# Subtracting run maxima on VectorE for six slots of eight and on TensorE for two, with the fences loaded in two parts and the zeroing moved into the loop

## The chip, the cores and the metric

The kernel runs on one core of a Trainium2 chip. The metric is device time in microseconds (us) of one execution; 3 runs of the kernel before gave a median of 3040.04. The engines are named as in the profile: PE is TensorE, DVE is VectorE, ACT is ScalarE, POOL is GpSimd, SP is SyncE (which here only issues DMAs).

## The reference, cut to what matters

A graph network: a layer with attention over the edges that end in one node, then two plain convolutions over the same edges. The change lies in the attention.

```python
w_m = (efeat @ W_msg + b_msg).reshape(E, in_f, -1)      # E = 100000 edges, 16 x 16 each
w_a = (efeat @ W_attn + b_attn).reshape(E, in_f, -1)
h_src = feat[src][:, :, None]
e1 = w_m * h_src                                         # messages
e2 = w_a * h_src                                         # scores
seg_max = jax.ops.segment_max(e2, dst, num_segments=N)   # edges are sorted by dst
ex = jnp.exp(e2 - seg_max[dst])
denom = jax.ops.segment_sum(ex, dst, num_segments=N)
attn = ex / denom[dst]
ft = jax.ops.segment_sum(e1 * attn, dst, num_segments=N)
...
x = _layernorm(x + ft.sum(axis=1))
x = _layernorm(x + gin_layers(x, src, dst))
```

## The kernel before

**Stages.** About 355 us of setup find where each node's edges begin, write a table of edge rows to DRAM and make small tables. Then comes the attention loop, the part that changes; after it some 80 us that join the runs' ends and divide, and some 750 us of convolutions.

**The loop.** Edges are put in groups of eight slots (G = 8), all eight of one node. A step t takes 128 groups, one on each partition, so 1024 edges; there are 111 steps, three buffers (b = t % 3) and a loop body of three steps on each engine. Each engine has a hand-written order and engines meet through semaphores. Consecutive groups of one node form a run.

- POOL, `fetch` (L582): gathers the edge rows of a step, `blk_f`, from DRAM with an indirect DMA. Block t needs the source features of its edges in the table already. Those are brought in the same loop: `collect(n)` issues eight gathers (L536) into `h_stage`, and SP's `keep_h(n)` (L375) writes them to the table and raises `h_out`. Nine blocks are collected ahead of the loop (HPRE) and the other 89 over 96 of POOL's iterations (`blocks_by`). POOL's iteration t is, in this order: fetch of block t+1 (waits for `h_out` of that block and for VectorE's scores of step t-2), eight gathers where a block falls into this iteration, `scatter` (L604) of the sums of step t-4.
- PE, `turn` (L692): transposes the edge rows into `bank[4]`; ACT copies them to `eft` (L947). PE, `message` (L701): eight products with the weights, two slots of which are one pair and one `slot_product`, into `quad` (banks 0 to 3), score and message beside each other.
- DVE, `score` (L1242): four times per step, multiplies a pair of slots by the source features into `em`. Then the maximum over the slots (L1268, L1273 twice, L1275) gives `gmax`, and L1278 makes `run_hot`, which sends a group to its run.
- PE, `turn_max` (L723): transposes `gmax` into `bank[6]`, so that groups lie along the free dimension; DVE scans it forwards and backwards (L1288, L1294), with `fence` keeping runs apart. `run_max` then holds each run's maximum, still turned.
- PE, `subtract` (L735, L737): four times per step, one for each pair of slots. It puts the pair's scores into a bank by a product with the identity and adds minus the run's maximum by two products with `minus_f`, which turn it back at the same time. ACT takes the exponential out of the bank into `em` (L952).
- DVE, `weigh` (L1250): two per step, message times exponential. PE, `total` (L713): eight per step, sums over runs in `bank[5]`; ACT keeps them (`keep_sums`, L963), POOL and SP write them out.

**The order.** In step t, PE does the subtraction of step t-1 and the totals of steps t-2 and t-1 between the messages of t and t+1. DVE ends a step with weigh, weigh, `raise_empty` (L1256, empty slots of step t+1), scans. ACT takes the exponentials of step t-1 as they come, then `keep_sums`, `keep_turned`, and `flags` of step t+3 (L942, waits for that block's fetch).

**Ahead of the loop.** SP loads `fence` whole (L406), then `ends_own` (L409, on which the last tables wait), then zeroes `ends_sums_d` and `node_sums` in DRAM from `pads` (L410 to L412). SP and POOL wait for these zeroes (`zeros_set`) before the loop.

## Time and profile before

| | us |
|---|---|
| median of 3 runs | 3040.04 (3037.18 to 3044.98) |
| profiled execution, its own time | 3038.93 |
| its span, first to last instruction | 3037.1 |
| PE busy over the span | 2478.2 (82%) |
| DVE busy | 1963.0 (65%) |
| POOL busy | 1203.1 (40%) |
| ACT busy | 647.8 (21%) |

The loop runs from about 355 to 2185 us. Over the whole span no engine is full; over the loop, PE is. A matrix product in f32 stands in the trace as two records, so a `total` is two records of L713 and a subtraction two of L735 and four of L737. A record's time contains the way through the array, so records of one engine overlap; the distance from start to start is what an instruction takes of the engine.

### The profile page before, as it was taken

How to read it: one execution, taken by the hardware profiler on the slowest of the kernel's cores; microseconds unless marked ns; L12 is line 12 of the kernel's file. 1: busy time of each engine (PE TensorE's matmuls, PEld its weight loads, DVE VectorE, ACT ScalarE, POOL GpSimd, SP SyncE). 2: the span in 40 equal slices, each digit the busy share in tenths (PEclk: the TensorE clock that was granted, in tenths of full speed). 3: DMA queues.
4: the chain of work that ended last, by engine and by line, in shares of the span. 5: the costliest groups of instructions: out<-in, count | busy, mean ns of one | idle time of the engine just before them, and what ended most of it. 6: DMA issues, size and time to landing. Idle time of an engine off the chain costs nothing.

```text
span 3037.1 us, 33944 instructions
## 1 busy us (share of the span) xinstructions
PE 2478.2 (82%) x8628; PEld 1225.3 (40%) x8629; DVE 1963.0 (65%) x4535; ACT 647.8 (21%) x1119; POOL 1203.1 (40%) x1152
## 2 busy tenths in 40 slices
PE   0000299999999999999999999999809888787798
PEld 0000155555555555555555555555402222222243
DVE  3432376676676666666666666666479999787800
ACT  2211022222222222222222222222200111111212
POOL 4737266566566566566566556322100000000000
PEclk9999999999999999999999999999959999899987
DMA  3335511111111111111111111000020000000000
GB/s 123 135 115 186 193 28 27 22 28 28 23 28 29 24 29 30 25 29 31 25 31 33 25 31 27 26 23 21 14 90 4 1 1 0 0 0 0 0 1 3
DMA packets 179496, 113.12 MB, mean 37 GB/s; under 512 B 145584, under 2 KB 158609, under 8 KB 178274
## 3 DMA queue, kind: packets, MB, share of 16 engines
q0 software_dynamic: 45856, 48.11, 6.8%
q1 hardware_dynamic: 128750, 31.43, 4.6%
q10 hardware_dynamic: 4832, 33.00, 2.7%
q14 instruction: 46, 0.38, 0.0%
q8 instruction: 12, 0.20, 0.0%
HBM read 64.75 MB, written 71.55 MB: 45 GB/s over the span
## 4 chain that ended last, share of the span: by engine, by line
PE 77%; DMA 8%; DVE 7%; issue 4%; POOL 2%; ACT 1%; ACTq 0%; SPq 0%; POOLq 0%; DVEq 0%
PE bank L713 24%; PE quad L819 13%; PE bank L737 12%; PE bank L735 12%; PE quad L701 6%; PE quad L857 3%; PE bank L692 2%; PE quad L815 1%; DMA wf<-in_L_gnn_b_msg 1%; PE quad L820 1%; PE bank L723 1%; DMA ends_owner_d<-ends_pair 1%; DMA edge_rows<-rows_f 1%; DMA srow<-dst_rows,found_i 1%; DVE hot_key L1378 1%
## 5 line engine op out<-in xcount | busy, mean ns | idle before, releaser
L536 POOL DMA_INDIRECT h_stage<-in_x,src_ring x784 | 815.5, 1040 | 238.9 <-issue 238.3
L713 PE MATMUL bank<-em,run_hot 128*128 128x512 f32 x1776 | 816.7, 592 | 1.3 <-ACT spb L963 0.9
L1242 DVE TENSOR_TENSOR em<-quad,blk_f 128x1024 f32<-128x1024 f32 x444 | 531.1, 1217 | 407.0 <-PE quad L701 405.3
L952 ACT ACTIVATE em<-bank 128x512 f32<-128x512 f32 x444 | 264.9, 597 | 1132.9 <-PE bank L737 1132.8
L819 PE MATMUL quad<-hot_key,hot_lo 128*128 128x500 bf16 x1260 | 460.0, 397 | 31.0 <-DVE hot_key L1378 0.8
L713 PEld LDWEIGHTS bank<-em,run_hot 128*128 128x128 f32 x1776 | 336.1, 189 | 308.7 <-issue 269.8
L735 PE MATMUL bank<-em,identf 128*128 128x512 f32 x888 | 456.2, 595 | 4.2 <-ACT em L952 3.5
L737 PE MATMUL bank<-minus_f,run_max 128*128 128x256 f32 x1776 | 457.8, 380 | 0.0
L737 PEld LDWEIGHTS bank<-minus_f,run_max 128*128 128x128 f32 x1776 | 338.5, 191 | 237.6 <-issue 214.2
L1378 DVE TENSOR_SCALAR hot_key<-iota_key,key_s 128x500 bf16<-128x500 f16 x1260 | 426.8, 339 | 0.0
L1250 DVE TENSOR_TENSOR em<-em 128x1024 f32<-128x1024 f32 x222 | 271.0, 1221 | 164.2 <-ACT em L952 164.2
L1377 DVE TENSOR_SCALAR hot_lo<-iota_lo,lo_s 128x128 bf16<-128x128 f16 x1260 | 305.4, 242 | 73.7 <-PE quad L819 73.1
L582 POOL DMA_INDIRECT blk_f<-edge_rows,est_i x97 | 128.9, 1329 | 391.9 <-DVE em L1242 215.9
L701 PE MATMUL quad<-wst,eft 100*128 100x512 bf16 x888 | 267.4, 382 | 0.6 <-DVE em L1242 0.5
L819 PEld LDWEIGHTS quad<-hot_key,hot_lo 128*128 128x128 bf16 x1260 | 122.8, 97 | 349.6 <-DVE hot_key L1378 314.8
L735 PEld LDWEIGHTS bank<-em,identf 128*128 128x128 f32 x888 | 168.7, 190 | 133.2 <-issue 104.5
L1018 ACT ACTIVATE cnt<-quad 128x500 f32 (+1 forms) x160 | 93.9, 587 | 518.3 <-PE quad L820 518.3
L815 PE MATMUL quad<-zero_b 128*128 128x500 bf16 x160 | 63.0, 394 | 135.0 <-issue 135.0
L1273 DVE TENSOR_TENSOR mx<-mx,em 128x512 f32<-128x512 f32 x222 | 152.4, 687 | 11.6
L701 PEld LDWEIGHTS quad<-wst,eft 100*128 100x128 bf16 x888 | 83.0, 99 | 82.8 <-issue 62.9
L947 ACT ACTIVATE eft<-bank 100x1024 bf16<-100x1024 bf16 x111 | 113.6, 1023 | 6.6 <-PE bank L692 6.6
L604 POOL DMA_INDIRECT node_sums<-spb,run_row x92 | 94.9, 1032 | 35.4 <-issue 26.2
(272 smaller groups left out, 1458.4 us busy)
## 6 DMA issues: line engine op xcount, KB each, us to landing
edge_rows<-rows_f ACTq DMA_DIRECT2D x8, 3222.7 KB
h_stage<-in_x,src_ring POOLq DMA_INDIRECT x784, 2.3
fence<-fence_d SPq DMA_DIRECT2D x1, 7680.0 KB, 35.6
node_sums<-pads SPq DMA_DIRECT2D x1, 6400.0 KB, 44.3
acc<-node_sums SPq DMA_DIRECT2D x5, 1280.0 KB, 12.1
ef_in<-in_edge_attr ACTq DMA_DIRECT2D x8, 781.2 KB
edge_rows<-h_stage SPq DMA_DIRECT2D x97, 64.0 KB, 3.2
ends_sums_d<-spb SPq DMA_DIRECT2D x222, 2.0 KB
```

The costliest lines, as they stand in the source:

```text
L536: pool.indirect_dma_start(h_stage[:, k, j, :], None, x, bass.IndirectOffsetOnAxis(ap=src_ring[:, c % 2, n % HCH, j:j + 1], axis=0)).then_i ...
L701: mm = pe.matmul(bank[j % 4][:, :], eft[:, b, j, :], wst[:, :], start=True, stop=True)
L713: mm = pe.matmul(bank[5][:, :], run_hot[:, b, :], em[:, b, j, :, :, :].rearrange("p i a o -> p (i a o)"), start=(j == 0), stop=(j == G - 1))
L735: pe.matmul(to[:, :].rearrange("p (k o) -> p k o", o=F), identf[:, :], scores(b, 2 * q, 2), start=True, stop=False)
L737: mm = pe.matmul(to[:, :].rearrange("p (j h c) -> p j h c", j=2, h=2)[:, :, h, :], run_max[:, b, h, :], minus_f[:, :].unsqueeze(1).to_broa ...
L819: pe.matmul(bank[b % 4][:, 0:CW], hot_lo[:, q, :], hot_key[:, q, :], start=False, stop=False).then_inc(hot_used, 1)
L952: act.activation(scores(b, 2 * q, 2), bank[7 - q % 2][:, :].rearrange("p (k o) -> p k o", o=F), ACT.Exp).then_inc(exp_done, 1)
L1242: dve.tensor_tensor(em[:, b, 2 * q:2 * q + 2, :, :, :].rearrange("p j i a o -> p j i (a o)"), quad[:, 2 * q % 4:2 * q % 4 + 2, :].rearrang ...
L1250: dve.tensor_tensor(messages(b, 4 * q, 4), messages(b, 4 * q, 4), scores(b, 4 * q, 4), ALU.mult).then_inc(weighed, 1)
L1273: dve.tensor_tensor(halves, halves, scores(b, 4 + 2 * q, 2), ALU.max).then_inc(max_taken, 1)
L1377: dve.tensor_scalar(hot_lo[:, q, :], iota_lo[:, :], lo_s[:, q, r:r + 1], None, ALU.is_equal)
L1378: dve.tensor_scalar(hot_key[:, q, :], iota_key[:, :], key_s[:, q, r:r + 1], None, ALU.is_equal).then_inc(hot_ready, 1)
```

## The change

1. `subtract` is done once per step, for the last pair (slots 6 and 7) alone, into `bank[6]`. For slots 0 to 5 PE turns the run's maxima back into `bank[7]` (`turn_back`, two transposes), and DVE subtracts them in place in `em`, with the bank as the second operand, repeated over the slots: one instruction for four slots, one for two (semaphore `shifted`). ACT then takes three exponentials per step and not four: four slots and two slots in place in `em`, two slots out of `bank[6]`.
2. The orders are rewritten. PE does all eight totals of step t-2 within step t, spread between the messages. DVE does one weigh before the scans and one after, and ends the step with the two subtractions.
3. `fence` comes in two DMAs, 4 x 128 columns and the rest; DVE waits for the first at step 0 and for both at step 2.
4. The zeroes come from a new tile, `zeros`, which POOL sets at the start of the loop; SP issues the three zeroing DMAs there, and SP and POOL wait for them at t = 3 and t = 4.

```diff
--- before.py
+++ after.py
...
+        zeros = sb("zeros", [P, 2 * C], F32, level1)
...
@@ -403,13 +404,10 @@
             sp.wait_ge(ends_ready, 1)
             sp.dma_start(ends_owner_d.rearrange("(t a) -> t a", a=2), ends_pair[:, :]).then_inc(ends_out_d, 16)
             sp.wait_ge(fence_out, 16)
-            sp.dma_start(fence[:, :, :].rearrange("p a s -> p (a s)"),
-                         fence_d.rearrange("(b a) s -> b (a s)", b=1).to_broadcast([P, 2 * S])).then_inc(fence_in, 16)
+            for s0, s1 in ((0, 4 * P), (4 * P, S)):
+                sp.dma_start(fence[:, :, s0:s1], fence_d[:, s0:s1].unsqueeze(0).to_broadcast([P, 2, s1 - s0])).then_inc(fence_in, 16)
             sp.wait_ge(ends_out_d, 16)
             sp.dma_start(ends_own[:, :], ends_owner_d.rearrange("(a p) -> a p", a=1).to_broadcast([P, ENDS])).then_inc(ends_in, 16)
-            sp.dma_start(ends_sums_d.rearrange("t a c -> t (a c)")[:, 0:C * 2], pads[0:T, 0:2 * C]).then_inc(zeros_set, 16)
-            sp.dma_start(ends_sums_d.rearrange("t a c -> t (a c)")[:, C * 2:C * 4], pads[0:T, 0:2 * C]).then_inc(zeros_set, 16)
-            sp.dma_start(node_sums.rearrange("(t p) c -> p t c", p=P), pads[:, 0:2 * C].unsqueeze(1).to_broadcast([P, NT, 2 * C])).then_inc(zeros_set, 16)
             for n in range(5, 6):
                 keep_h(n)
             sp.wait_ge(ends_rows, 1)
@@ -427,12 +425,17 @@
 
             for n in range(6, HPRE):
                 keep_h(n)
+            sp.wait_ge(zeros_ready, 1)
+            for k in range(2):
+                sp.dma_start(ends_sums_d[:, k, :], zeros[0:T, :]).then_inc(zeros_set, 16)
+            sp.dma_start(node_sums.rearrange("(t p) c -> p t c", p=P), zeros[:, :].unsqueeze(1).to_broadcast([P, NT, 2 * C])).then_inc(zeros_set, 16)
             sp.dma_start(x_sb[:, 0:NT - 1, :], x[0:(NT - 1) * P, :].rearrange("(t p) f -> p t f", p=P)).then_inc(in_x, 16)
             sp.dma_start(x_sb[0:N - (NT - 1) * P, NT - 1, :], x[(NT - 1) * P:N, :]).then_inc(in_x, 16)
-            sp.wait_ge(zeros_set, 48)
             for t in range(HSTEPS):
                 for n in range(blocks_by(t), blocks_by(t + 1)):
                     keep_h(n)
+                if t == 3:
+                    sp.wait_ge(zeros_set, 48)
                 if t >= 3:
                     spill(t - 3, t % 3)
             n3 = loops(sp)
@@ -615,12 +618,14 @@
 
             fetch_early(0)
             pool.memset(ends_max[:, :, :, :], -BIG).then_inc(ends_clear, 1)
+            pool.memset(zeros[:, :], 0.0).then_inc(zeros_ready, 1)
             pool.sem_inc(row_copied, HSTEPS)
-            pool.wait_ge(zeros_set, 48)
             for t in range(HSTEPS):
                 fetch_early(t + 1)
                 for n in range(blocks_by(t), blocks_by(t + 1)):
                     collect(n)
+                if t == 4:
+                    pool.wait_ge(zeros_set, 48)
                 if t >= 4:
                     scatter(t - 4, (t - 4) % 3, run_row[:, t - 4:t - 3])
             n3 = loops(pool)
@@ -718,23 +723,25 @@
             def turn_max(t, b):
 
                 pe.wait_ge(max_taken, 4 * t + 4)
-                ge(pe, exp_done, PAIRS * t)
+                ge(pe, exp_done, 3 * t)
                 for h in range(2):
                     mm = pe.transpose(bank[6][:, h * P:(h + 1) * P], gmax[:, b, h * P:(h + 1) * P], identf[:, :])
                 mm.then_inc(max_turned, 1)
 
-            def subtract(t, b, q):
-
-                if q == 0:
-                    pe.wait_ge(run_scanned, 4 * t + 4)
-                if q >= 2:
-                    pe.wait_ge(exp_done, PAIRS * t + q - 1)
-                else:
-                    ge(pe, exp_done, PAIRS * t + q - 1)
-                to = bank[7 - q % 2]
-                pe.matmul(to[:, :].rearrange("p (k o) -> p k o", o=F), identf[:, :], scores(b, 2 * q, 2), start=True, stop=False)
+            def turn_back(t, b):
+
+                pe.wait_ge(run_scanned, 4 * t + 4)
+                ge(pe, shifted, 2 * t)
                 for h in range(2):
-                    mm = pe.matmul(to[:, :].rearrange("p (j h c) -> p j h c", j=2, h=2)[:, :, h, :], run_max[:, b, h, :],
+                    mm = pe.transpose(bank[7][:, h * P:(h + 1) * P], run_max[:, b, h, :], identf[:, :])
+                mm.then_inc(runs_back, 1)
+
+            def subtract(t, b):
+
+                pe.wait_ge(run_scanned, 4 * t + 4)
+                pe.matmul(bank[6][:, :].rearrange("p (k o) -> p k o", o=F), identf[:, :], scores(b, 6, 2), start=True, stop=False)
+                for h in range(2):
+                    mm = pe.matmul(bank[6][:, :].rearrange("p (j h c) -> p j h c", j=2, h=2)[:, :, h, :], run_max[:, b, h, :],
                                    minus_f[:, :].unsqueeze(1).to_broadcast([P, 2, P]), start=False, stop=(h == 1))
                 mm.then_inc(runs_subtracted, 1)
 
@@ -745,32 +752,22 @@
                         if before >= 2:
                             total(t - 2, (b + 1) % 3, j)
 
-                def subtracts(*pairs):
-                    for q in pairs:
-                        if before >= 1:
-                            subtract(t - 1, (b + 2) % 3, q)
-
-                subtracts(0, 1)
+                if before >= 1:
+                    subtract(t - 1, (b + 2) % 3)
                 for j in (4, 5):
                     message(t, b, j)
-                totals(4, 5)
+                totals(0, 1, 2)
                 for j in (6, 7):
                     message(t, b, j)
-                subtracts(2)
+                totals(3, 4, 5)
+                turn_max(t, b)
                 totals(6, 7)
-                subtracts(3)
                 if left >= 2:
                     turn(t + 2, (b + 2) % 3)
                 if left >= 1:
-                    for j in (0, 1):
+                    for j in range(4):
                         message(t + 1, (b + 1) % 3, j)
-                turn_max(t, b)
-                if left >= 1:
-                    for j in (2, 3):
-                        message(t + 1, (b + 1) % 3, j)
-                if before >= 1:
-                    for j in range(G // 2):
-                        total(t - 1, (b + 2) % 3, j)
+                turn_back(t, b)
 
             for t in range(2):
                 turn(t, t)
@@ -784,12 +781,10 @@
                     step(3 * i + b, b)
             for b in range(3):
                 step(3 * n3 - 3 + b, b, 3, 2 - b)
-            for q in range(PAIRS):
-                subtract(3 * n3 - 1, 2, q)
-            for j in range(G // 2, G):
-                total(3 * n3 - 2, 1, j)
-            for j in range(G):
-                total(3 * n3 - 1, 2, j)
+            subtract(3 * n3 - 1, 2)
+            for b in (1, 2):
+                for j in range(G):
+                    total(3 * n3 - 3 + b, b, j)
 
             pe.wait_ge(ends_factor, 1)
             for a in range(2):
@@ -946,10 +941,12 @@
                 ge(act, slot_product, PAIRS * (t - 2))
                 act.activation(eft[:, b, :, :].rearrange("p g e -> p (g e)"), turned[0:KROWS, :], ACT.Copy).then_inc(eft_done, 1)
 
-            def exps(t, b, *pairs):
-                for q in pairs:
-                    act.wait_ge(runs_subtracted, PAIRS * t + q + 1)
-                    act.activation(scores(b, 2 * q, 2), bank[7 - q % 2][:, :].rearrange("p (k o) -> p k o", o=F), ACT.Exp).then_inc(exp_done, 1)
+            def exps(t, b):
+                for q, n in ((0, 4), (1, 2)):
+                    act.wait_ge(shifted, 2 * t + q + 1)
+                    act.activation(scores(b, 4 * q, n), scores(b, 4 * q, n), ACT.Exp).then_inc(exp_done, 1)
+                act.wait_ge(runs_subtracted, t + 1)
+                act.activation(scores(b, 6, 2), bank[6][:, :].rearrange("p (k o) -> p k o", o=F), ACT.Exp).then_inc(exp_done, 1)
 
             def keep_ends(t, b):
                 act.wait_ge(run_scanned, 4 * t + 4)
@@ -965,13 +962,10 @@
             def step(t, b, i, before=3, left=3):
 
                 if before >= 1:
-                    exps(t - 1, (b + 2) % 3, 0, 1)
+                    exps(t - 1, (b + 2) % 3)
                     keep_ends(t - 1, (b + 2) % 3)
-                    exps(t - 1, (b + 2) % 3, 2)
                 if before >= 2:
                     keep_sums(t - 2, (b + 1) % 3, i - 1 if b < 2 else i)
-                if before >= 1:
-                    exps(t - 1, (b + 2) % 3, 3)
                 if left >= 2:
                     keep_turned(t + 2, (b + 2) % 3)
                 if left >= 3:
@@ -990,9 +984,8 @@
                     step(3 * i + b, b, i)
             for b in range(3):
                 step(3 * n3 - 3 + b, b, n3 - 1, 3, 2 - b)
-            exps(3 * n3 - 1, 2, 0, 1)
+            exps(3 * n3 - 1, 2)
             keep_ends(3 * n3 - 1, 2)
-            exps(3 * n3 - 1, 2, 2, 3)
             keep_sums(3 * n3 - 2, 1, n3 - 1)
             keep_sums(3 * n3 - 1, 2, n3 - 1)
 
@@ -1246,7 +1239,7 @@
 
             def weigh(t, b, q):
 
-                dve.wait_ge(exp_done, PAIRS * t + 2 * q + 2)
+                dve.wait_ge(exp_done, 3 * t + 2 * q + 1)
                 dve.tensor_tensor(messages(b, 4 * q, 4), messages(b, 4 * q, 4), scores(b, 4 * q, 4), ALU.mult).then_inc(weighed, 1)
 
             def raise_empty(t, b, i):
@@ -1276,12 +1269,11 @@
                                   ALU.max).then_inc(max_taken, 1)
                 dve.nop(nofuse=True)
                 dve.tensor_scalar(run_hot[:, b, :], iotaf[:, :], run_col[:, bass.ds(t, 1)], None, ALU.is_equal).then_inc(run_hot_ready, 1)
+                raise_empty(t + 1, (b + 1) % 3, i if b < 2 else i + 1)
                 if before >= 1:
-                    for q in range(2):
-                        weigh(t - 1, (b + 2) % 3, q)
-                raise_empty(t + 1, (b + 1) % 3, i if b < 2 else i + 1)
-                if isinstance(t, int) and t == 0:
-                    dve.wait_ge(fence_in, 16)
+                    weigh(t - 1, (b + 2) % 3, 0)
+                if isinstance(t, int) and t in (0, 2):
+                    dve.wait_ge(fence_in, (1 + t // 2) * 16)
                 dve.wait_ge(max_turned, t + 1)
                 for h in range(2):
                     dve.nop(nofuse=True)
@@ -1292,6 +1284,13 @@
                     dve.nop(nofuse=True)
                     back = run_max[:, b, h, ::-1]
                     dve.tensor_tensor_scan(back, fence[:, 1, bass.ds(t * P, P)], back, 0.0, ALU.add, ALU.max).then_inc(run_scanned, 1)
+                if before >= 1:
+                    weigh(t - 1, (b + 2) % 3, 1)
+                dve.wait_ge(runs_back, t + 1)
+                for q, n in ((0, 4), (1, 2)):
+                    slots = em[:, b, 4 * q:4 * q + n, :, 0, :]
+                    dve.tensor_tensor(slots, slots, bank[7][:, 0:C].rearrange("p (i o) -> p i o", i=F).unsqueeze(1)
+                                      .to_broadcast([P, n, F, F]), ALU.subtract).then_inc(shifted, 1)
 
             raise_empty(0, 0, 0)
             for t in range(3):
```

PE, the first step of the loop body before: from the subtraction of the step before to the messages 6 and 7.

```order
L735 MATMUL bank7<-em,identf 128x512
L737 MATMUL bank7<-minus_f,run_max 128x2x128 x2
L735 MATMUL bank6<-em,identf 128x512
L737 MATMUL bank6<-minus_f,run_max 128x2x128 x2
L73 ISA
L701 MATMUL quad<-wst,eft 128x512 x2
L710 ISA
L713 MATMUL bank5<-em,run_hot 128x512 x2
L73 REGISTER_ALU
L701 MATMUL quad<-wst,eft 128x512 x2
```

The same place after (L742 and L744 are the subtraction, L706 the messages, L718 the totals).

```order
L742 MATMUL bank6<-em,identf 128x512
L744 MATMUL bank6<-minus_f,run_max 128x2x128 x2
L73 ISA
L706 MATMUL quad<-wst,eft 128x512 x2
L73 REGISTER_ALU
L715 ISA
L718 MATMUL bank5<-em,run_hot 128x512 x3
L73 REGISTER_ALU
L706 MATMUL quad<-wst,eft 128x512 x2
L718 MATMUL bank5<-em,run_hot 128x512
```

One subtraction is left ahead of the messages 4 and 5, and three totals stand between the two pairs of messages where two stood.

DVE, the end of a step before, from the last maximum on.

```order
L1275 TENSOR_TENSOR gmax<-mx 128x256
L1278 REGISTER_ALU
L1278 TENSOR_SCALAR run_hot<-iotaf,run_col 128x128
L1250 TENSOR_TENSOR em<-em 128x64x16 x2
L1254 ISA
L1256 ISA
L1256 TENSOR_TENSOR blk_f<-blk_f,gate 128x8x16
L1288 ISA
L1288 SCALAR_TENSOR_TENSOR run_max<-fence,bank 128x128 x2
L1294 ISA
L1294 SCALAR_TENSOR_TENSOR run_max<-fence,run_max 128x128 x2
```

The same place after (L1243 is weigh, L1292 the new subtraction).

```order
L1249 TENSOR_TENSOR blk_f<-blk_f,gate 128x8x16
L1242 ISA
L1243 TENSOR_TENSOR em<-em 128x64x16
L1280 ISA
L1280 SCALAR_TENSOR_TENSOR run_max<-fence,bank 128x128 x2
L1286 ISA
L1286 SCALAR_TENSOR_TENSOR run_max<-fence,run_max 128x128 x2
L1242 REGISTER_ALU
L1243 TENSOR_TENSOR em<-em 128x64x16
L1292 TENSOR_TENSOR em<-em,bank 128x64x16
L1292 TENSOR_TENSOR em<-em,bank 128x32x16
```

One weigh has moved behind the scans, and two instructions that read a bank follow it.

## Rows read from the trace of the kernel before

**Rows 1.** The page's 40 slices of the span: busy tenths of PE.

```profile
PE   0000299999999999999999999999809888787798
```

**Rows 2.** Chain that ended last, 1000 to 1030 us: start, length, engine, line, records.

```profile
1004.06 3.43 PE bank L713 x8
1007.49 0.86 PE bank L735 x2
1008.35 0.86 PE bank L737 x4
...
1010.94 0.43 PE quad L701 x2
...
1019.56 0.31 PE bank L723 x2
...
1020.31 3.43 PE bank L713 x8
```

**Rows 3.** Timeline of DVE over one step: start, length, line, operation, count, idle before.

```profile
1207.53 0.68 DVE L1268 TENSOR_TENSOR mx<-em 128x512 f32<-128x512 f32 x1
1208.54 1.23 DVE L1242 TENSOR_TENSOR em<-quad,blk_f 128x1024 f32<-128x1024 f32 x1 [0.33 <-PE quad L701]
1209.68 1.48 DVE L1273 TENSOR_TENSOR mx<-mx,em 128x512 f32<-128x512 f32 x2
1211.19 0.42 DVE L1275 TENSOR_TENSOR gmax<-mx 128x256 f32<-128x256 f32 x1
...
1211.73 1.22 DVE L1250 TENSOR_TENSOR em<-em 128x1024 f32<-128x1024 f32 x1
1214.33 1.22 DVE L1250 TENSOR_TENSOR em<-em 128x1024 f32<-128x1024 f32 x1 [1.38 <-ACT em L952]
...
1215.67 0.72 DVE L1288 TENSOR_TENSOR_SCAN run_max<-fence,bank 128x128 f32<-128x128 f32 x2
1216.31 0.71 DVE L1294 TENSOR_TENSOR_SCAN run_max<-fence,run_max 128x128 f32<-128x128 f32 x2
1216.94 2.33 DVE L1242 TENSOR_TENSOR em<-quad,blk_f 128x1024 f32<-128x1024 f32 x2
```

**Rows 4.** The page's costliest groups: ACT's copy of turned rows, one per step.

```profile
L947 ACT ACTIVATE eft<-bank 100x1024 bf16<-100x1024 bf16 x111 | 113.6, 1023 | 6.6 <-PE bank L692 6.6
```

**Rows 5.** Timeline of POOL over one iteration in mid loop.

```profile
1161.87 1.39 POOL L582 DMA_INDIRECT blk_f<-edge_rows,est_i  x1 [2.77 <-DVE em L1242]
1163.56 1.46 POOL L536 DMA_INDIRECT h_stage<-in_x,src_ring  x1 [0.30 <-issue]
1165.32 0.94 POOL L536 DMA_INDIRECT h_stage<-in_x,src_ring  x1 [0.30 <-issue]
...
1174.33 1.01 POOL L604 DMA_INDIRECT node_sums<-spb,run_row  x1 [0.30 <-issue]
```

**Rows 6.** Timeline of POOL late in the loop: three fetches, one scatter.

```profile
1834.92 0.97 POOL L582 DMA_INDIRECT blk_f<-edge_rows,est_i  x1 [3.67 <-DMA edge_rows<-h_stage]
...
1846.41 1.09 POOL L604 DMA_INDIRECT node_sums<-spb,run_row  x1 [0.30 <-issue]
1851.40 0.97 POOL L582 DMA_INDIRECT blk_f<-edge_rows,est_i  x1 [3.90 <-DMA edge_rows<-h_stage]
...
1888.72 0.97 POOL L582 DMA_INDIRECT blk_f<-edge_rows,est_i  x1 [3.97 <-DMA edge_rows<-h_stage]
```

**Rows 7.** Timeline of PE: the two largest idle stretches inside the loop.

```profile
1892.87 1.12 PE L735 MATMUL bank<-em,identf 128*128 128x512 f32 x2 [1.22 <-ACT em L952]
...
1911.18 1.62 PE L735 MATMUL bank<-em,identf 128*128 128x512 f32 x2 [1.80 <-ACT em L952]
```

**Rows 8.** Busy time by stretch: PE, PEld, DVE, ACT, POOL, granted clock, DMA share, GB/s.

```profile
1911.70:1915.10 3.40, 3.40 (x7) 2.03 (x6) 2.09 (x4) 0.57 (x2) 2.17 (x2) 0.50 0.24 80
```

**Rows 9.** Chain that ended last, ahead of the loop.

```profile
304.87 27.32 DMA ends_own<-ends_owner_d
```

**Rows 10.** The page's DMA issues: KB each, us from issue to landing.

```profile
node_sums<-pads SPq DMA_DIRECT2D x1, 6400.0 KB, 44.3
```

More of the change, by code:

```diff
@@ L291, in program @@
         (
[L292 to L293 removed]
+            runs_ready, runs_turned, ends_ready, ends_out_d, ends_in, ends_rows, ends_rows_out, ends_rows_in, zeros_ready, zeros_set, run_hot_ready, run_scanned,
+            row_copied, ends_clear, scan_done, runs_back, runs_subtracted, shifted, ends_kept, ends_sums_in, ends_less, ends_factor, ends_turned, ends_scaled, ends_added, ends_evicted, ends_set
         ) = [sem(n) for n in (
[L295 to L296 removed]
+            "runs_ready runs_turned ends_ready ends_out_d ends_in ends_rows ends_rows_out ends_rows_in zeros_ready zeros_set run_hot_ready run_scanned "
+            "row_copied ends_clear scan_done runs_back runs_subtracted shifted ends_kept ends_sums_in ends_less ends_factor ends_turned ends_scaled ends_added ends_evicted ends_set").split()]
         node_in = [sem(f"node_in{i}") for i in range(5)]
```

4 lines of the change are left out of this document (removed).

## The prediction

> **What bounds the kernel now.** I read the 40 slices first: PE stands at 9 tenths through the whole attention loop and nowhere else so steadily [rows 1]. The chain that ended last says the same of one step [rows 2]: every piece of it is PE, and from one group of four totals to the next it is 1020.31 - 1004.06 = 16.25 us without a gap. There are 111 steps (one copy of turned rows per step, 111 in all [rows 4]), so the loop is 111 x 16.25 = 1804 us of the profiled execution's 3038.93. The timeline of DVE shows the other side: it waits within the step, for the messages of slots 6 and 7 and for the exponentials [rows 3]. POOL waits too, 2.77 us ahead of its fetch [rows 5].
>
> **PE after the change.** Four totals are 3.43 us, so one is 0.86; one subtraction is 0.86 + 0.86 = 1.72; two messages 0.43; the two transposes of `turn_max` 0.31 [rows 2]. A step is 8 x 0.86 + 4 x 1.72 + 4 x 0.43 + 0.31 = 15.79, and what is left of 16.25, 0.46, is `turn`. The change takes three subtractions (5.16) and adds `turn_back`, two transposes of f32 like those of `turn_max`, 0.31. PE's work falls to 11.40 us per step.
>
> **DVE after the change.** Start to start [rows 3]: a score 1209.68 - 1208.54 = 1.14; the first maximum 0.68; the two maxima that wait on each other 1211.19 - 1209.68 = 1.51; `gmax` and `run_hot` 1211.73 - 1211.19 = 0.54; a weigh and `raise_empty` 1215.67 - 1214.33 = 1.34; four scans 1216.94 - 1215.67 = 1.27. Added are a subtraction over 1024 and one over 512 elements. No row shows one with a bank as repeated second operand. The nearest are a score (bank and SBUF operand, 1024 elements, 1.14) and a weigh (both operands SBUF, 1.22 long), which agree, so I take 1.14, and 0.65 for the half, near the first maximum's 0.68. From below I keep half of both, since no row excludes a faster form; from above twice. DVE's work is 4 x 1.14 + 0.68 + 1.51 + 0.54 + 1.34 + 1.14 + 1.27 + 1.14 + 0.65 = 12.83 us, more than PE's 11.40.
>
> **The new step, followed once round.** Let 0 be the end of the last scan of step t-1, 0.08 behind the start of the next instruction (1216.31 + 0.71 against 1216.94 [rows 3]). DVE: weigh to 1.06, subtractions to 2.20 and 2.85, scores 0 to 2 to 6.27, first maximum to 6.95. PE: its subtraction ends about 2.6; messages 4 and 5 wait for score 0, done at 2.85 + 1.23 = 4.08, and take PE to 4.57; three totals (2.57) to 7.14; messages 6 and 7 are readable some 0.6 later, 7.75. So score 3 starts at 7.75 and not 6.95: a stall of 0.80. Then 8.89, the two maxima 10.40, `gmax` and `run_hot` 10.94, `raise_empty` and weigh 12.28, scans 13.55, last scan done 13.63. `gmax` was done at 10.82, so `turn_max` has 1.4 us to spare. `turn_back`: PE has `turn_max` (from 10.88), two totals, `turn`, four messages, 0.31 + 1.72 + 0.46 + 0.86, free at 14.23; its two transposes are readable 0.44 later, 14.67. DVE wants them at 13.63 + 1.06 = 14.69: just in time. Each tenth that PE is later costs a tenth of a step. **I take 13.65 us**, DVE-bound, with PE idle about 1.5 us ahead of messages 4 and 5 and 0.7 ahead of `turn_max`.
>
> ACT's longer exponential (1024 elements, 1.02 like the copy of [rows 4]) has some 7 us until weigh wants it, so I cost it at nothing; without that cover it would be 1.02 per step.
>
> **POOL is late next.** One iteration with eight gathers is 1174.33 + 1.01 + 0.30 - 1161.87 = 13.77 us [rows 5], a little over 13.65; seven iterations of 96 have no gathers, so on average POOL keeps up (about 13.0). But by `blocks_by` a block is collected ever later: the gathers of block n fall in iteration ceil(96(n - 8)/89) - 1, its fetch is first in iteration n - 1. Up to n = 84 a whole iteration lies between, from 85 to 97 none. Then fetch waits until the last gather has landed, SP has written it, and that has landed: the 3.67, 3.90 and 3.97 us behind the scatter [rows 6]. From fetch to fetch there it is 16.48, and (1888.72 - 1851.40)/2 = 18.66, which has an iteration's hitch in it. Before, 16.25 hid nearly all of that; 13.65 will not. I take 17.3 for those 13 steps (bounds 16.5 and 18.7). PE's two idle stretches, 1.22 and 1.80 [rows 7], lie in this part and go with the old order, together with the 3.40 us at half clock behind the second [rows 8], 1.7 lost: 4.7 us in all.
>
> **The sum.** Before 1804 + 4.7. After 98 x 13.65 + 13 x 17.3 = 1337.7 + 224.9 = 1562.6, less about 8 (an estimate, 0 to 20) for what a fetch may be late before anyone waits: 1554.6. The gain is 254; 3038.93 - 254 = 2785.
>
> **The other edits.** Fence in two parts: the chain ahead of the loop goes through `ends_own` [rows 9], queued on SP behind all of the fence in both kernels; 0, bounds -3 and +3. The zeroing, 44.3 us from issue to landing [rows 10], is queued behind `ends_own` before, so moving it takes nothing off that chain. In the loop SP issues it ahead of `keep_h(9)`, whose block is wanted eight steps later; POOL's and SP's waits come at t = 4 and t = 3, by the new step some 40 to 55 us after the issue. I take 1 us, with 0 and 44 as ends, should it all be waited for. The memset of `zeros` delays the second fetch by about half a us. After the loop, three subtractions fewer and four totals more stand in line, -5.2 and +3.4: within 3.
>
> **One rule against the change.** Of two gathers in one iteration one took 1.46 us and one 0.94 [rows 5]. The Trainium skill (SBUF — State Buffer, Who interferes with whom) says that a VectorE instruction with two SBUF inputs contends with a GpSimd instruction that reads SBUF, and that the second to start fully blocks. If POOL stood still for all of DVE's such work, some 6 us per step, its iteration would be over 18 us and the loop slower than now; the trace of before, where POOL waits instead, disagrees in size.
>
> **The rivals.**
> - *POOL bounds the whole loop.* It no longer waits, so it meets more of DVE's two-operand work; at 0.52 us per hit (1.46 - 0.94 [rows 5]), one to two more hits give 14.3 to 14.8. About 0.65 on some 70 steps: 2785 + 45 = 2830. Against it: seven light iterations.
> - *No late part.* If the round trip of gather, write and fetch hides behind slack, all steps are 13.65: 3038.93 - 4.7 - 111 x 2.6 = 2746. Against it: [rows 6].
> - *The clock, in part.* PE is idle 1.5 us in every step. A gap of 1.22 left the clock alone, one of 1.80 [rows 7] was followed by 3.40 us at 0.50, 1.2 GHz [rows 8]. If each step had such a stretch behind the gap, totals and messages 6 and 7 would come 1.7 later, a step 15.35: 2785 + 98 x 1.7 = 2952. The Trainium skill (TensorE: Matmul & The Clock Gate, A second HAM failure mode) tells of a kernel whose engine idles between groups of matmuls until its clock swings; by that rule this rival holds, and [rows 8] agrees for the longer gap.
> - *The clock, throughout: slower.* If PE stayed at 1.2 GHz, its 11.40 would be 22.80 per step and PE the bound: the loop 111 x 22.80 = 2531 in place of 1555: 2785 + 976 = 3761. It decides once (16.25 - 11.40)/11.40 = 43% of PE's work runs at half clock. Against it: a PE that falls behind has no gaps.
> - *The subtraction doesn't run at a score's pace.* At twice, 1.8 more per step: 2785 + 98 x 1.8 = 2961.
>
> **How the numbers follow.** Forecast 0.60, POOL throughout 0.14, no late part 0.09, clock in part 0.08, dear subtraction 0.04, clock throughout 0.03, something else 0.02. The likeliest is 2785 for the profiled execution; the median of the runs stands 1.1 above it, so 2786. Its own bounds: step 13.4 to 13.9 (25 us either way), late part -10 to +25. With the first two rivals the range is 2735 to 2860, which leaves out about 2 in 10. Faster by over 0.3% (what a measurement of this kernel can tell from no change) 0.93, within 0.02, slower 0.05.
>
> **What would show it.** Right: 13.65 from `turn_back` to `turn_back` in mid loop, DVE over 90% busy there, a wait of about 0.8 ahead of score 3, an idle PE of about 1.5 ahead of messages 4 and 5 at clock 1.00; from fetch 85 on 17 to 18 us per step with POOL waiting for `edge_rows`; the two new instructions at 1.22 and 0.7 long; `ends_own` landing at 332. Wrong: clock under 1.00 in mid loop, POOL without waits before fetch 85, a DVE that waits for `turn_back`, or steps of 13.65 to the end.

## The result and the profile after

| | before | after |
|---|---|---|
| median of 4 runs each, same chip | 3042.14 us | 2794.82 us (2791.79 to 2796.31) |
| span of the profiled execution | 3037.1 | 2793.2 |
| PE busy | 2478.2 (82%) | 1979.0 (71%) |
| DVE busy | 1963.0 (65%) | 2137.2 (77%) |

The changed kernel takes 0.9187 of the time before, 95% interval [0.9171, 0.9203]. The forecast was 2786. In the listing of after, L706 is the message, L718 the total, L728 `turn_max`, L736 `turn_back`, L742 and L744 the subtraction left on PE, L1235 the score, L1243 weigh, L1292 the new subtraction, L585 the fetch.

The page's slices (tenths, of some 70 us each; answer to [rows 1]): PE has gone from 9 to 8 through the loop and DVE is at 9. In the three slices from about 1536 us both drop to 7, and the granted clock falls to 8.

```profile
PE   0000068888888888888888777887088888878797
...
DVE  4433179999999999999998777996799988878601
...
PEclk9999999999999999999999889999599999999887
```

The timeline of DVE over one step in mid loop (columns as in [rows 3]):

```profile
1003.14 1.82 DVE L1292 TENSOR_TENSOR em<-em,bank 128x1024 f32<-128x1024 f32 x2
1004.87 3.48 DVE L1235 TENSOR_TENSOR em<-quad,blk_f 128x1024 f32<-128x1024 f32 x3
1008.27 0.68 DVE L1261 TENSOR_TENSOR mx<-em 128x512 f32<-128x512 f32 x1
1009.80 1.22 DVE L1235 TENSOR_TENSOR em<-quad,blk_f 128x1024 f32<-128x1024 f32 x1 [0.85 <-PE quad L706]
...
1015.60 1.21 DVE L1243 TENSOR_TENSOR em<-em 128x1024 f32<-128x1024 f32 x1
1016.74 1.82 DVE L1292 TENSOR_TENSOR em<-em,bank 128x1024 f32<-128x1024 f32 x2
```

From subtraction to subtraction the step is 1016.74 - 1003.14 = 13.60 us, and DVE stands still once in it, 0.85 us ahead of score 3. The two subtractions take 1004.87 - 1003.14 = 1.73. There is no wait for `turn_back`.

The timeline of PE in the same step (it answers to [rows 2]):

```profile
1006.15 0.60 PE L706 MATMUL quad<-wst,eft 100*128 100x512 bf16 x2 [1.32 <-DVE em L1235]
1006.59 2.74 PE L718 MATMUL bank<-em,run_hot 128*128 128x512 f32 x6
1009.17 0.60 PE L706 MATMUL quad<-wst,eft 100*128 100x512 bf16 x2
1009.60 2.74 PE L718 MATMUL bank<-em,run_hot 128*128 128x512 f32 x6
1013.01 0.43 PE L728 MATMUL bank<-identf,gmax 128*128 128x128 f32 x2 [0.68 <-DVE gmax L1268]
```

Busy time by stretch of after (columns as in [rows 8]). In 500 us of mid loop DVE is busy 463.48, 93%, and the clock is full; late in the loop it is 0.89.

```profile
1000.00:1500.00 500.00, 426.68 (x1548) 206.26 (x1547) 463.48 (x661) 141.60 (x259) 361.58 (x341) 1.00 0.18 34
...
1500.00:1700.00 200.00, 149.25 (x473) 71.03 (x472) 147.04 (x210) 42.77 (x77) 120.80 (x110) 0.89 0.14 27
```

The timeline of POOL, one iteration in mid loop and the late part (it answers to [rows 5] and [rows 6]):

```profile
1039.13 1.37 POOL L607 DMA_INDIRECT node_sums<-spb,run_row  x1 [0.30 <-issue]
1040.81 1.65 POOL L585 DMA_INDIRECT blk_f<-edge_rows,est_i  x1 [0.30 <-issue]
1042.76 0.94 POOL L539 DMA_INDIRECT h_stage<-in_x,src_ring  x1 [0.30 <-issue]
...
1054.41 1.64 POOL L585 DMA_INDIRECT blk_f<-edge_rows,est_i  x1 [0.30 <-issue]
...
1474.27 1.39 POOL L585 DMA_INDIRECT blk_f<-edge_rows,est_i  x1 [7.66 <-DVE em L1235]
...
1653.88 0.98 POOL L585 DMA_INDIRECT blk_f<-edge_rows,est_i  x1 [4.33 <-DMA edge_rows<-h_stage]
...
1691.58 0.97 POOL L585 DMA_INDIRECT blk_f<-edge_rows,est_i  x1 [3.92 <-DMA edge_rows<-h_stage]
...
1709.59 1.00 POOL L585 DMA_INDIRECT blk_f<-edge_rows,estc  x1 [0.98 <-POOL estc L598]
```

In mid loop fetch follows fetch by 13.60 with no wait but the 0.30 of issue. There are few exceptions. Behind an iteration without gathers fetch waits for DVE's scores, as the 7.66 us ahead of 1474.27 show. Between 1474.27 and 1709.59 lie 13 steps, 18.10 us each, and fetch waits there for the write of the block's edge rows. How that reaches DVE is seen on ACT, in a step of that part:

```profile
1657.23 0.24 ACT L937 ACTIVATE blk_f<-gate 128x8 bf16 x1 [11.67 <-DMA blk_f<-edge_rows,est_i]
1657.34 1.56 ACT L947 ACTIVATE em<-em 128x1024 f32<-128x1024 f32 x2
```

`flags` (L937) of the fetched block stands 11.67 us at the head of ACT's queue, and behind it are the exponentials of the step (L947). For these DVE waits 2.74 us ahead of its weigh and PE 4.70 us ahead of `turn_max`, and behind PE's gap the granted clock falls to 0.50 (the last row, a stretch):

```profile
1658.42 1.22 DVE L1243 TENSOR_TENSOR em<-em 128x1024 f32<-128x1024 f32 x1 [2.74 <-ACT em L947]
```

```profile
1659.44 0.69 PE L728 MATMUL bank<-identf,gmax 128*128 128x128 f32 x2 [4.70 <-ACT em L949]
1659.92 3.62 PE L718 MATMUL bank<-em,run_hot 128*128 128x512 f32 x4
```

```profile
1659.40:1662.80 3.40, 3.36 (x6) 1.71 (x7) 2.71 (x6) 0.08 (x1) 2.79 (x3) 0.50 0.06 6
```

Four records of totals take 3.62 us there, where they take 1.88 at full clock. Ahead of the loop, the chain of after (it answers to [rows 9]): `ends_own` lands at 333.55, where it landed at 332.19 before.

```profile
303.77 29.78 DMA ends_own<-ends_owner_d
```

### The profile page after: what moved, and what is told of

The parts are those of the page before. It is cut to its first block, busy times and chain, and to the rows that moved or that the text cites. A ratio compares the mean times of both kernels' runs of the same rounds, so it can differ in the third digit from the quotient of the medians.

```text
span 2793.2 us, 30580 instructions
## 1 busy us (share of the span) xinstructions
PE 1979.0 (71%) x6852; PEld 855.9 (31%) x6853; DVE 2137.2 (77%) x4757; ACT 609.6 (22%) x1008; POOL 1202.3 (43%) x1153
## 4 chain that ended last, share of the span: by engine, by line
DVE 39%; PE 26%; issue 17%; DMA 10%; POOL 5%; DVEq 2%; ACT 1%; ACTq 0%; POOLq 0%; SPq 0%
PE bank L718 10%; DVE hot_key L1377 7%; PE quad L814 6%; DVE mx L1266 5%; DVE hot_lo L1376 4%; DVE em L1243 4%; DVE em L1235 4%; PE quad L706 4%; POOL h_stage L539 3%; PE quad L852 3%; DVE em L1292 2%; DVE run_max L1286 2%; DVE run_max L1280 2%; DMA edge_rows<-h_stage 1%; DMA wf<-in_L_gnn_b_msg 1%
## 5 line engine op out<-in xcount | busy, mean ns | idle before, releaser
L539 POOL DMA_INDIRECT h_stage<-in_x,src_ring x784 | 795.7, 1015 | 239.0 <-issue 239.0
L718 PE MATMUL bank<-em,run_hot 128*128 128x512 f32 x1776 | 830.8, 601 | 0.9 <-ACT spb L960 0.9
L1235 DVE TENSOR_TENSOR em<-quad,blk_f 128x1024 f32<-128x1024 f32 x444 | 521.8, 1217 | 100.7 <-PE quad L706 100.7
L718 PEld LDWEIGHTS bank<-em,run_hot 128*128 128x128 f32 x1776 | 331.4, 192 | 306.6 <-issue 279.8
L706 PE MATMUL quad<-wst,eft 100*128 100x512 bf16 x888 | 253.0, 387 | 145.8 <-DVE em L1235 145.7
L1243 DVE TENSOR_TENSOR em<-em 128x1024 f32<-128x1024 f32 x222 | 268.6, 1210 | 16.9 <-ACT em L947 16.7
L960 ACT ACTIVATE spb<-bank 128x512 f32<-128x512 f32 x111 | 66.3, 597 | 887.8 <-PE bank L718 887.8
L585 POOL DMA_INDIRECT blk_f<-edge_rows,est_i x97 | 138.9, 1432 | 196.9 <-DVEq L1228 60.6
L1292 DVE TENSOR_TENSOR em<-em,bank 128x1024 f32<-128x1024 f32 x222 | 201.7, 950 | 27.3 <-PE bank L736 27.3
L947 ACT ACTIVATE em<-em 128x1024 f32<-128x1024 f32 x222 | 174.3, 832 | 52.4 <-DVE em L1292 50.0
L706 PEld LDWEIGHTS quad<-wst,eft 100*128 100x128 bf16 x888 | 74.4, 99 | 283.5 <-DVE em L1235 192.0
L728 PE MATMUL bank<-identf,gmax 128*128 128x128 f32 x222 | 50.1, 309 | 112.2 <-DVE gmax L1268 73.3
L607 POOL DMA_INDIRECT node_sums<-spb,run_row x92 | 108.0, 1174 | 37.2 <-issue 26.2
L942 ACT ACTIVATE eft<-bank 100x1024 bf16<-100x1024 bf16 x111 | 113.1, 1019 | 17.4 <-PE bank L697 17.4
L742 PE MATMUL bank<-em,identf 128*128 128x512 f32 x222 | 114.5, 597 | 0.2 <-issue 0.2
```

The source lines that it names most:

```text
L539: pool.indirect_dma_start(h_stage[:, k, j, :], None, x, bass.IndirectOffsetOnAxis(ap=src_ring[:, c % 2, n % HCH, j:j + 1], axis=0)).then_i ...
L585: pool.indirect_dma_start(blk_f[:, b, :, :].rearrange("p g r -> p (g r)"), None, edge_rows[0:past, :], bass.IndirectOffsetOnAxis(ap=index, ...
L706: mm = pe.matmul(bank[j % 4][:, :], eft[:, b, j, :], wst[:, :], start=True, stop=True)
L718: mm = pe.matmul(bank[5][:, :], run_hot[:, b, :], em[:, b, j, :, :, :].rearrange("p i a o -> p (i a o)"), start=(j == 0), stop=(j == G - 1))
L947: act.activation(scores(b, 4 * q, n), scores(b, 4 * q, n), ACT.Exp).then_inc(exp_done, 1)
L1235: dve.tensor_tensor(em[:, b, 2 * q:2 * q + 2, :, :, :].rearrange("p j i a o -> p j i (a o)"), quad[:, 2 * q % 4:2 * q % 4 + 2, :].rearrang ...
```

## The experiments

All times are medians. Experiments 1 and 2 look at the late part, 3 at the stall, 4 to 6 at TensorE's clock, 7 at the setup; 8 joins what helped. They ran on three chips, on which the kernel before took 3049.47 (1 on after, 3, 4, 7), 3041.80 (1 on before, 2, 5, 8) and 3049.72 (6). Each ratio is to the kernel before on the same chip, but a difference in us between two experiments may be off by some 8. Where that matters, the loop of the profiled execution is compared, from its first `keep_ends` (one per step on ACT) to its last: 1790.4 us in before, 1544.5 in after.

### 1. Blocks collected a little earlier (after, and before)

The last blocks are collected two iterations earlier, so that a whole iteration lies between the gathers of a block and its fetch to the end. The same line is changed in the kernel before.

```diff
-            return min(NBLK, HPRE + 89 * t // 96)
+            return min(NBLK, HPRE + 89 * t // 94)
```

> The changed kernel with one number different: the 89 blocks of source features are gathered over 94 of POOL's iterations and not 96, so that a whole iteration always lies between a block's gathers and its fetch. Theory (the 13 late steps wait for the round trip of gather, write and fetch, and not for an engine): the fetches 85 to 97, now 17 to 19.7 us apart, come every 13.6 us, the half-clock stretches between 1534 and 1720 us go with them, and the time falls by 13 x (18.0 - 13.6) less about 10 for the slack there is, 45 to 55 us: 2740 to 2750. Rival (the late steps are long because TensorE stands at half clock there, or because POOL's own work of 13.8 us catches up): the late steps stay at 17 us or more, or the whole loop goes to 13.8 and more; 2780 to 2800.

After with it: 2744.44 us, 0.9000 of before [0.8986, 0.9014], 50.4 less than after; the loop is 50.7 shorter. Busy time by stretch in the part that was late:

```profile
1500.00:1630.00 130.00, 111.23 (x408) 53.81 (x406) 120.96 (x177) 36.41 (x67) 99.66 (x94) 1.00 0.21 38
```

DVE is at 93% and the clock at 1.00: mid loop goes on, and the steps are 13.60 to the end. So what starts the late part is the wait for the round trip of gather, write and fetch; the lower clock there was its consequence, and its share of the 50.4 is not separated.

> The kernel before with its gathers over 94 iterations and not 96. Theory (at a step of 16.25 the round trip of gather, write and fetch is hidden but for its last two steps): the steps of 19.1, 17.7 and 18.3 us go and nothing else, 5 to 7 us, so 0.998 of the time before. Rival (the late part cost the kernel before more than its two idle stretches show): 20 us or more.

Before with it: 3033.55 us, 0.9977 [0.9967, 0.9986], about 8 us, and the loop is 6.0 shorter, where 5 to 7 was expected. The same flaw cost 6 to 8 us while a step was 16.25 long, and 50 under a step of 13.60.

### 2. Fewer blocks ahead of the loop

The number of late steps is changed from 13 to 23, with the rest of the schedule kept.

```diff
-HPRE = 9
+HPRE = 6
...
-            return min(NBLK, HPRE + 89 * t // 96)
+            return min(NBLK, HPRE + 92 * t // 96)
```

> The changed kernel with 6 blocks gathered ahead of the loop and not 9, and 92 and not 89 in it, so that for 23 blocks (75 to 97) and not 13 no whole iteration lies between gathers and fetch. Theory (each such block costs what the round trip exceeds the step by): 10 more steps of 18 in place of 13.6, 44 us slower than the changed kernel, 2835 to 2845. Rival (the late part is tied to the end of the gathers, or to the clock there): no change, 2795.

2831.94 us, 0.9312 [0.9296, 0.9327]: 37.1 more than after. Ten late steps more at 18.1 - 13.6 = 4.5 would be 45; the loop grew by 41.8, and three blocks fewer ahead of the loop gave 2.9 back. The price per late step holds within a tenth.

### 3. Two totals, not three, between the pairs of messages

DVE's stall ahead of score 3 is to go: messages 6 and 7 come one total earlier.

```diff
-                totals(0, 1, 2)
+                totals(0, 1)
                 for j in (6, 7):
                     message(t, b, j)
-                totals(3, 4, 5)
+                totals(2, 3, 4, 5)
```

> The changed kernel with two totals and not three between the messages 4, 5 and 6, 7, and four and not three behind them. Theory (the step is VectorE's 12.8 us and a stall of 0.85 ahead of score 3, which waits for the three totals): the stall goes, the mid-loop step falls from 13.60 to what POOL's iteration allows, 13.0 to 13.2, and the time by 35 to 50 us: 2745 to 2760, with the late steps still at 18. Rival (the step is set by TensorE's turning back at the end of the step): the same work lies ahead of it, the stall moves there, step 13.5 to 13.6, time within 10 us of 2795.

2716.02 us, 0.8909 [0.8895, 0.8922], 78.8 less than after (81.4 in the loop): right in its sign, and more than the 35 to 50 expected. Timelines of DVE and of POOL with this order:

```profile
1003.73 1.80 DVE L1292 TENSOR_TENSOR em<-em,bank 128x1024 f32<-128x1024 f32 x2
...
1009.52 1.23 DVE L1235 TENSOR_TENSOR em<-quad,blk_f 128x1024 f32<-128x1024 f32 x1
...
1016.48 1.80 DVE L1292 TENSOR_TENSOR em<-em,bank 128x1024 f32<-128x1024 f32 x2
```

```profile
1001.13 1.12 POOL L585 DMA_INDIRECT blk_f<-edge_rows,est_i  x1 [0.30 <-issue]
1002.55 0.95 POOL L539 DMA_INDIRECT h_stage<-in_x,src_ring  x1 [0.30 <-issue]
...
1012.55 1.01 POOL L607 DMA_INDIRECT node_sums<-spb,run_row  x1 [0.30 <-issue]
1013.87 1.12 POOL L585 DMA_INDIRECT blk_f<-edge_rows,est_i  x1 [0.30 <-issue]
```

Score 3 has no wait, and the step is 1016.48 - 1003.73 = 12.75, DVE's work without a gap. The expectation had POOL bound the step at 13.0 to 13.2, from an iteration of 13.77 [rows 5]. POOL's iteration is 12.74 here: its fetch takes 1.12 in place of 1.65 and its scatter 1.01 in place of 1.37. So POOL's price is no constant: in after, fetch and scatter were stretched, and POOL had no wait left in such an iteration, yet it was not the bound. What stretched them stands in DVE's timeline of after:

```profile
1040.39 1.22 DVE L1243 TENSOR_TENSOR em<-em 128x1024 f32<-128x1024 f32 x1
...
1042.80 1.21 DVE L1243 TENSOR_TENSOR em<-em 128x1024 f32<-128x1024 f32 x1
```

The fetch of 1040.81 began 0.80 us before the first weigh ended and took 1.65. The gather of 1042.76 began 0.04 before the second weigh did and took 0.94, like any undisturbed one. Between 500 and 1000 us of after POOL runs 344 indirect DMAs. The 72 that began within a weigh or one of the last two maxima, which read both operands from SBUF, grew by the rest of that instruction less 0.09 to 0.15. The other 272 grew by 0.02 at most over 0.94 for a gather or fetch and 1.01 for a scatter, among them 200 that began within a score or the new subtraction, which read a bank. So POOL was held to the end of the DVE instruction that it ran into. That this is what ties its iteration to DVE's step is argued from these rows; no experiment changed it. Without any hold its iteration would be some 12.5 us, an estimate from nine times 0.94 + 0.30 and once 1.01 + 0.30.

### 4. All eight slots subtracted on VectorE

The last subtraction on PE goes too, DVE's second instruction takes four slots, and ACT takes two exponentials of four slots each. The order of the rest stays. The diff is cut; the counts that the semaphores wait for follow.

```diff
-                if before >= 1:
-                    subtract(t - 1, (b + 2) % 3)
                 for j in (4, 5):
                     message(t, b, j)
...
-                for q, n in ((0, 4), (1, 2)):
+                for q, n in ((0, 4), (1, 4)):
```

> The changed kernel with all eight slots subtracted by VectorE (two instructions over four slots) and none by TensorE, which saves 1.72 us of TensorE per step and two records groups; ScalarE takes two exponentials. Theory (VectorE's work is on the path at its full price): VectorE gets 1.14 - 0.60 = 0.54 us more per step, mid-loop step 14.1, on some 98 steps 50 us: 2840 to 2850. Rival (TensorE, or the turning back, is the bound): the step stays at 13.6 or falls, 2780 to 2800.

3117.12 us, 1.0227 [1.0212, 1.0243]: slower than before the change, and some 270 us above what was expected. One step on PE:

```profile
1008.38 1.03 PE L706 MATMUL quad<-wst,eft 100*128 100x512 bf16 x2 [3.58 <-DVE em L1230]
1009.21 5.29 PE L718 MATMUL bank<-em,run_hot 128*128 128x512 f32 x6
1014.33 0.60 PE L706 MATMUL quad<-wst,eft 100*128 100x512 bf16 x2
...
1025.45 1.04 PE L706 MATMUL quad<-wst,eft 100*128 100x512 bf16 x2 [3.58 <-DVE em L1230]
```

With the subtraction gone PE waits 3.58 us ahead of messages 4 and 5. Behind that gap six records of totals take 5.29 and not 2.74, messages 6 and 7 come that much later, and the step is 1025.45 - 1008.38 = 17.07. DVE waits 3.69 us ahead of score 3, where it waited 0.85 in after. Over 1000 us of the loop the granted clock is 0.80, between its two levels of 1.2 and 2.4 GHz:

```profile
500.00:1500.00 1000.00, 752.13 (x2119) 324.86 (x2118) 774.79 (x1057) 225.86 (x351) 586.24 (x552) 0.80 0.15 26
```

### 5. The same work, with totals in the gap

As experiment 4 (the diff is against it), but three totals stand where the subtraction stood.

```diff
+                totals(0, 1, 2)
                 for j in (4, 5):
                     message(t, b, j)
-                totals(0, 1, 2)
+                totals(3)
                 for j in (6, 7):
                     message(t, b, j)
-                totals(3, 4, 5)
+                totals(4, 5)
                 turn_max(t, b)
```

> The kernel with all eight slots on VectorE (3117 us, steps of 17.07, TensorE idle 3.58 us ahead of messages 4 and 5 in each and then 6.8 us at half clock) with the same work on every engine, but three totals put ahead of messages 4 and 5, one between them and messages 6 and 7, two behind. Theory (the idle stretch of 3.58 us, not VectorE's or TensorE's amount of work, makes that kernel slow): the stretch shrinks to 1.0, the clock stays at 1.00 in mid loop, the step is VectorE's 12.74 + 0.54 = 13.3, the time about 2765 with the late steps at 18. Rival (VectorE's subtraction over all slots, or TensorE at its own work of 9.7 us, is what costs): steps stay at 17, time at 3100.

2799.41 us, 0.9207 [0.9191, 0.9222]: 318 us less than experiment 4, for the same instructions in another order. So the order and not the amount of work made experiment 4 slow; but the time is 34 above the expectation. PE's timeline and a stretch behind its first gap tell why:

```profile
1015.78 0.69 PE L728 MATMUL bank<-identf,gmax 128*128 128x128 f32 x2 [2.31 <-DVE gmax L1264]
1016.26 3.21 PE L718 MATMUL bank<-em,run_hot 128*128 128x512 f32 x4
...
1024.58 0.60 PE L706 MATMUL quad<-wst,eft 100*128 100x512 bf16 x2 [1.00 <-DVE em L1231]
...
1030.51 0.43 PE L728 MATMUL bank<-identf,gmax 128*128 128x128 f32 x2 [2.31 <-DVE gmax L1264]
1030.78 1.88 PE L718 MATMUL bank<-em,run_hot 128*128 128x512 f32 x4
...
1043.70 0.43 PE L728 MATMUL bank<-identf,gmax 128*128 128x128 f32 x2 [2.31 <-DVE gmax L1264]
```

```profile
1015.50:1018.90 3.40, 3.12 (x6) 1.57 (x7) 3.40 (x9) 0.00 (x0) 2.16 (x2) 0.50 0.33 48
```

The gap has moved to `turn_max`, 2.31 us. Behind it the clock falls in about every third or fourth step, with 3.40 us at 0.50: the first `turn_max` shown takes 0.69 and its four records 3.21, the second 0.43 and 1.88. A disturbed step is 1030.51 - 1015.78 = 14.73, an undisturbed one 1043.70 - 1030.51 = 13.19.

### 6. The gap split in two

Against experiment 5, one total is moved from behind `turn_max` to ahead of it.

```diff
-                totals(4, 5)
+                totals(4, 5, 6)
                 turn_max(t, b)
-                totals(6, 7)
+                totals(7)
```

> All eight slots subtracted on VectorE as in the run before, with the same order of TensorE but for one total: the seventh stands ahead of turn_max and no longer behind it. In the run before, TensorE stood still 1.00 us ahead of messages 4 and 5 and 2.31 us ahead of turn_max in each step, VectorE's step was 13.19, and about every third or fourth step took 14.7 to 14.9 behind a stretch of 3.40 us at granted clock 0.50 (42 of them in the loop). The work per step is the same here; the 2.31 us become 1.45, and what PE gains there it waits ahead of turn_back. Theory (the longest gap decides whether the clock falls: 1.33 us never did it, 2.31 in a third of the steps, 3.58 in each): no half-clock stretch outside the 13 late steps, every step 13.2, 2799.4 - about 29 x 1.6 = 2753, between 2745 and 2760. Rival (what PE idles in a step altogether decides, 3.3 us of 13.2 in both): the stretches stay, 2795 to 2805.

2757.86 us, 0.9039 [0.9023, 0.9054]: 41.6 less, for one moved total (41.5 in the loop). PE in mid loop and, last, late in the loop, and a stretch of mid loop:

```profile
1010.35 0.43 PE L728 MATMUL bank<-identf,gmax 128*128 128x128 f32 x2 [1.45 <-DVE gmax L1264]
...
1017.61 0.61 PE L706 MATMUL quad<-wst,eft 100*128 100x512 bf16 x2 [1.51 <-DVE em L1231]
...
1612.34 0.44 PE L728 MATMUL bank<-identf,gmax 128*128 128x128 f32 x2 [3.88 <-ACT em L945]
```

```profile
500.00:1500.00 1000.00, 770.38 (x2718) 333.02 (x2716) 987.63 (x1363) 287.27 (x451) 724.45 (x703) 1.00 0.22 34
```

Two gaps of about 1.5 stand where one of 2.31 and one of 1.00 stood, the clock is 1.00, and every mid-loop step is about 13.17. PE has the same work per step in both and the undisturbed steps differ by 0.02, so its idle time per step is the same too; what differs is how it is divided. The length of a single gap is no rule, though: from 1612.30 to 1622.50, right behind the gap of 3.88, the granted clock is 1.00, while a gap of 1.80 in before had half clock behind it [rows 7, rows 8].

### 7. The setup put back

`fence` in one DMA and the zeroes ahead of the loop, as before; the loop as after. The diff is cut to `fence`; the three zeroing DMAs and their waits are moved back likewise.

```diff
-            for s0, s1 in ((0, 4 * P), (4 * P, S)):
-                sp.dma_start(fence[:, :, s0:s1], fence_d[:, s0:s1].unsqueeze(0).to_broadcast([P, 2, s1 - s0])).then_inc(fence_in, 16)
+            sp.dma_start(fence[:, :, :].rearrange("p a s -> p (a s)"),
+                         fence_d.rearrange("(b a) s -> b (a s)", b=1).to_broadcast([P, 2 * S])).then_inc(fence_in, 16)
```

> The changed kernel with its two setup edits undone: the fences in one DMA, the zeroing from the old tile ahead of the loop, both waits there. Theory: neither edit is on the chain that ends last, 2795 within 5 us. Rival: the zeroing in the loop costs (its traffic beside the first gathers), up to 20 us faster without it; or it freed the chain ahead of the loop, up to 20 us slower without it.

2796.76 us, 0.9169 [0.9157, 0.9182], 1.9 above after in us and below it in the ratio, with overlapping intervals: these two edits together can't be told from nothing.

### 8. Experiments 1 and 3 together

> Both single edits that gained, in one kernel: gathers over 94 iterations, and two totals between the messages. Theory (late steps and the stall ahead of score 3 are separate terms): steps of 12.74 from end to end, 13 late steps of 18 gone, 2716 - 13 x (18.0 - 12.74) + 10 = about 2658, between 2650 and 2670. Rival (POOL, which shows no waits at 12.74, cannot carry two more iterations with gathers): steps of 13 and more, 2670 to 2700.

2650.71 us, 0.8716 [0.8702, 0.8731]: faster than both kernels, 144.1 under after, more than the 50.4 + 78.8 of the two alone. In the loops it is 144.2 against 50.7 + 81.4, so 12.1 more; 13 late steps that each lose 0.85 more against a step of 12.75 would be 11. Its loop, over 1000 us, has DVE at 99% and the clock at 1.00:

```profile
500.00:1500.00 1000.00, 896.38 (x3301) 439.99 (x3300) 989.06 (x1416) 301.13 (x548) 734.64 (x752) 1.00 0.21 36
```

## Why the prediction held, and where its sum was off

- **PE is relieved and DVE becomes the bound: right.** 13.60 us per step against 13.65, the stall 0.85 against 0.80, PE idle 1.32 and 0.68 against 1.5 and 0.7. Experiment 3 took the stall alone away and the step fell by exactly it. The working's 4.57 for the end of messages 4 and 5 is 0.06 above its own terms, 4.08 + 0.43, for which it gives no row; without it the stall would have been 0.74.
- **The price of the new subtraction: right.** 1.73 for the two against 1.14 + 0.65 = 1.79, no dearer than the score of [rows 3].
- **`turn_back` just in time: right.** In mid loop DVE never waits for it.
- **The late part: right in its place, mis-sized.** The term "13 x 17.3" measured 13 x 18.10 = 235.3, 10.4 us more. The value taken was fair by the rows of before: POOL's own iteration with the wait in place of its last 0.30 is 13.77 + 3.67 - 0.30 to 13.77 + 3.97 - 0.30, 17.1 to 17.4. What had grown is the wait, 3.92 to 4.41 in most steps; two steps, of 19.2 and 19.7, have 5.64 and 6.17. Experiment 1 makes the rival without a late part true, and its 2744.44 stands beside the 2746 put on that.
- **The span in one sum.** The loop fell from 1790.4 to 1544.5, that is by 245.9, over 110 steps, for which the prediction's 254 less one step of 2.6 gives 251.4. The late steps take 10.4 off. Mid loop adds 97 x 0.05 = 4.9. The slack was 7.4 and not 8: POOL's 13 late intervals exceed 13.60 by 58.5 in sum, DVE's steps only by 51.1. Idle and half clock cost before 6.0 and not 4.7, as experiment 1 on before shows. That makes 246.6; the 0.7 left is rounding and the shorter first and last steps. The step ahead of the first `keep_ends` didn't gain its 2.6: it comes 3.1 later, 1.4 of it since `ends_own` lands later. After the loop 1.0 more is gone than was taken off. Together the span fell by 243.9 and not 254.
- **Other edits at about nothing: right,** as a pair (experiment 7).
- **POOL throughout: not so, though its sign was there.** The prediction named "POOL without waits before fetch 85" as a mark of this rival, and that is what mid loop shows in nearly every iteration with gathers, 13.60 from fetch to fetch with 0.30 of issue. It was a bad mark. POOL's iteration stretched itself to DVE's step: two of its ten instructions took 1.65 and 1.35, the rest 0.94, and under a step of 12.75 it took 12.74. The two-operand rule of the Trainium skill (SBUF — State Buffer, Who interferes with whom) agrees in that POOL's instructions are held by the DVE instruction that was there first (experiment 3). A POOL that stands still for all of DVE's such work, with which the prediction worked the rule out, is not what happens: in after two of an iteration's ten instructions run into such work, and they grow by 0.3 to 0.7 us each.
- **The clock in part: not in this kernel, but close.** With a gap of 1.32 the rival fell in mid loop. Experiment 4 is this rival come true: without the two slots on PE the gap is 3.58, and a step is 17.07 - 13.17 = 3.9 us longer than in experiment 6 with the same instructions. Of this the half clock is 2.9: the six records of totals take 5.29 in place of 2.74, and the two messages 1009.21 - 1008.38 = 0.83 from start to start in place of 0.44. Most of the rest is the stall ahead of score 3, which experiment 4's order keeps. The prediction had put the clock's price at 1.7. The Trainium skill's account of idle gaps between groups of matmuls that make the clock swing (TensorE: Matmul & The Clock Gate, A second HAM failure mode) is what experiments 4 and 5 show; 1.32 in each step, in after, and 1.51 in experiment 6 did not do it.
- **Experiment 4's expectation missed** on the step that the clock would stay up: DVE's work alone was costed, and no row of before had a gap as long as 3.58 within a step ([rows 7] has 1.80, already with a fall behind it).

Not tried: ACT's `flags` put behind the exponentials, which should keep a late fetch from holding them up; and the new orders with the old subtraction, so what the orders alone are worth is not shown.

## What to carry to other kernels

When work leaves the engine that bounds a loop, follow the new step once round in time, since the two numbers that decided here, a stall of 0.85 us and a gap of 1.32, stand in no sum of work. Here it paid to fill TensorE's gaps with work that has time (totals of an older step) and to split a long gap in two; a move that only took work off TensorE cost more than it saved (experiment 4). And look at every schedule that was loose enough under the old step: the collecting of blocks cost 6 to 8 us before and 50 after, and one constant mends it.

## What the runs showed that was not expected

- Granted clock against the longest gap of PE in each mid-loop step: 1.00 with 1.32 (after), 1.33 (experiment 8) and 1.51 (experiment 6); about one step in three or four with 3.40 us at half clock with 2.31 (experiment 5); each step at half clock for a part with 3.58 (experiment 4). The same instructions took 3117, 2799 and 2758 us in three orders. A single gap of 3.88 with full clock behind it and one of 1.80 with half clock show that the length alone does not decide.
- A POOL iteration of ten indirect DMAs took 13.77, 13.60 or 12.74 us, by how many of them began within a weigh or a maximum of VectorE and how much of that was left. In after it kept VectorE's step with no wait in any queue, so a missing wait did not show that an engine was the bound.
